# A triangular inverse by columns: terms summed by VectorE, or by TensorE in PSUM

### What is the reference?

```python
k_beta = k * beta[..., None]; v_beta = v * beta[..., None]
A = einsum('bhncd,bhnmd->bhncm', k_beta, k)
M = where(stril, A, 0.0) + eye(chunk)
u = solve_triangular(M, v_beta, lower=True)
w = solve_triangular(M, k_beta, lower=True)
def step(S, inp):                       # over the chunks
    u_i = u_i - w_i @ S
    attn = where(tril_incl, q_i @ k_i.T, 0.0)
    o_i = q_i @ S + attn @ u_i
    S = S + k_i.T @ u_i
```

### What does the change do?

Columns 0 to 3 stay on VectorE as they are. Ahead of them one new VectorE instruction (`scalar_tensor_tensor`) fills the entries just below the diagonal from column 4 on, which are minus nm times beta. Then, for j = 4 to 30:

- VectorE makes the terms of column j as before, into one of two buffers in turn, and signals TensorE.
- TensorE adds the terms of rows j+2 and below into sums in PSUM: matmuls with the identity as weights and the terms as moving operand, accumulating. The rows lie in six runs over five banks, so one step is one to six matmuls. The run whose bank VectorE reads in this step comes last, behind VectorE's finish.
- VectorE finishes one row, j+1: minus the sum in PSUM minus the newest terms. It waits for the sums of column j-1.
- The sums begin with minus what columns 0 to 3 left in rows 5 to 31 (`first_sums`, six matmuls with minus the identity, which POOL makes).

The subtraction over all rows below (L1855) is gone from column 4 on. The finished rows are turned in groups of four at fixed places between the sums, all through bank 5. The last rows are turned as 28 and 29, 30, 31; VectorE spreads row 30, ScalarE the others.

The products of queries 0 to 2 move ahead of the loop, with three buffers for the spread queries and 14 transposes of the identity behind the first two; product 3 comes behind the last turned row. ScalarE's copy of the values takes the place of POOL's. POOL scales Wo and masks groups 0 to 2 behind the first sums, inside the loop, and group 3 behind it. The 24 transposes ahead of the last rows are gone.

```diff
+                def sum_terms(j):
+                    pe.wait_ge(terms_ready, READY_BEFORE + j - ALONE + 1)
+                    being_read = run_of(j + 1)[3]
+                    runs = sorted((run for run in row_runs if run[1] > j + 2), key=lambda run: run[3] == being_read)
+                    for run in runs:
+                        if run[3] == being_read:
+                            pe.wait_ge(inv_done, j - ALONE + 2)
+                        start = max(run[0], j + 2)
+                        last = nc.tensor.matmul(summed_rows(run, start, run[1], j + 1), ident[:],
+                                                new_terms(j, start, run[1]), start=False, stop=True,
+                                                skip_group_check=True)
+                    last.then_inc(terms_summed, 1)
...
+                pe.wait_ge(nm_kept, QUADS)
+                query_gram(0)
+                stay_warm(STAY_WARM)
+                query_gram(1)
+                stay_warm(STAY_WARM)
+                query_gram(2)
+                first_sums()
+                for j in range(ALONE, CH - 2):
+                    sum_terms(j)
+                    if j in TURN_AFTER:
+                        k = TURN_AFTER[j]
+                        pe.wait_ge(inv_done, max(1, (k + 1) * ROWS - ALONE))
                         if k:
-                            pe.wait_ge(qk_kept, k)
-                        gram(k_t, queries, k, Q_GRAM_BANKS).then_inc(qk_done, 1)
-                pe.wait_ge(spread_on_act, 1)
-                for n in range(WARM_AGAIN):
-                    nc.tensor.transpose(ps[:, 0, 0:P], ident[:], ident[:])
...
+                            pe.wait_ge(spread_on_act, k)
+                        turn_rows(k, TURN_BANKS[k], range(k * ROWS, (k + 1) * ROWS))
...
+                query_gram(3)
...   # ScalarE
+                spread_queries(1)
+                keep_qk(0)
+                spread_queries(2)
+                keep_qk(1)
+                keep_qk(2)
+                act.wait_ge(n_turned, QUADS)
+                for which, part in enumerate((K_, V_)):
+                    nc.scalar.copy(key_value[:, :, :, which], qkv[:, :, part - 1]).then_inc(pairs_ready, 1)
...
+                spread(QUADS - 1, CH - 4, 2)
+                spread(QUADS + 1, CH - 1, 1)
+                keep_qk(3)
...   # POOL
-                g_.tensor_copy(key_value[:, :, :, 1], qkv[:, :, V_ - 1]).then_inc(pairs_ready, 1)
+                g_.tensor_scalar(minus_ident, ident[:], -1.0, 0.0, ALU.mult, ALU.add).then_inc(minus_made, 1)
+                pool.wait_ge(terms_summed, SUMMED_BEFORE + 1)
...
+                for g in range(GROUPS - 1):
+                    mask_queries(g)
...   # VectorE, columns from 4 on
+                    made.then_inc(terms_ready, 1)
+                    dve.wait_ge(terms_ready, READY_BEFORE + j - ALONE + 1)
+                    dve.wait_ge(terms_summed, SUMMED_BEFORE + j - ALONE + 1)
+                    V.scalar_tensor_tensor(inv[:, i, :, 0:j], summed_rows(run_of(i), i, i + 1, j)[:, 0], -1.0,
+                                           new_terms(j, i, i + 1)[:, 0, :, 0:j], ALU.mult, ALU.subtract) \
+                        .then_inc(inv_done, 1)
```

More of the change, by code:

```diff
@@ L220, in sem, with sem_again @@
             self.named[name] = self.ctx.enter_context(self.nc.semaphore(name))
+        return self.named[name]
+    def sem_again(self, name, earlier):
+        self.named[name] = self.named[earlier]
         return self.named[name]
@@ L1441, in delta_attention @@
         key_value = n_t[:].rearrange("p n h i -> p (n h i)").rearrange("p (n h a d) -> p n h a d", n=NCH, h=HH, a=2)
-        terms = core.after_proj[:, 0:8 * P]
+        terms = [core.after_proj[:, k * 8 * P:(k + 1) * 8 * P] for k in range(2)]
+        minus_ident = core.after_proj[:, 16 * P:17 * P]
+        minus_made, MINUS = sem("masks_order"), core.pool_count[0] + 1
+        row_runs = [(8, 16, 16, 0, 0), (24, 28, 32, 1, 0), (28, 32, 32, 2, 0), (16, 21, 24, 3, 0), (21, 24, 24, 4, 0),
+                    (1, 8, 8, 4, 288)]
+        TURN_BANKS = (5,) * 7 + (0, 3, 1)
+        TURN_AFTER = {8: 0, 10: 1, 13: 2, 17: 3, 21: 4, 25: 5, 28: 6}
+        ALONE, STAY_WARM = 4, 14
         y_part = core.after_proj[:, 8 * P:16 * P].rearrange("p (k n a f) -> p k n a f", k=2, n=2, a=HG)
@@ L1461, in delta_attention @@
         Q_GRAM_BANKS = (6, 7)
-        queries = core.after_proj[:, 8 * P:24 * P].rearrange("p (h n q i) -> p h n q i", h=H4, n=GROUP, q=G)
+        queries = [area[:, at:at + 16 * P].rearrange("p (h n q i) -> p h n q i", h=H4, n=GROUP, q=G)
+                   for at in (0, 2048, 4096, 8192)]
         queries_spread, qk_done, qk_kept = sem("queries_spread"), sem("qk_done"), sem("qk_kept")
@@ L1507, in w_rows, with run_of, summed_rows, new_terms @@
             return (w_t[:, 2 * p:2 * p + 2].rearrange("p n q i -> p (n q i)"), ps[:, W_BANKS[p % 2], 0:2 * P])
+        def run_of(i):
+            return [run for run in row_runs if run[0] <= i < run[1]][0]
+        def summed_rows(run, start, stop, width):
+            first, _, own, bank, at = run
+            size = (run[1] - first) * G * own
+            return (ps[:, bank, at:at + size].rearrange("p (i q c) -> p i q c", q=G, c=own)
+                    [:, start - first:stop - first, :, 0:width])
+        def new_terms(j, start, stop):
+            below = CH - 1 - j
+            return (terms[j % 2][:, 0:below * G * (j + 1)].rearrange("p (i q c) -> p i q c", q=G, c=j + 1)
+                    [:, start - j - 1:stop - j - 1])
         def spread_rows(r, count, side):
@@ L1541, in _, with query_gram @@
-                pe.wait_ge(spread_on_act, 1)
-                for n in range(WARM_AGAIN):
-                    nc.tensor.transpose(ps[:, 0, 0:P], ident[:], ident[:])
[L1544 to L1547, removed]
+                def query_gram(g):
+                    pe.wait_ge(queries_spread, g + 1)
+                    if g:
+                        pe.wait_ge(qk_kept, g)
+                    gram(k_t, queries[g], g, Q_GRAM_BANKS).then_inc(qk_done, 1)
@@ new lines, in first_sums @@
+                def first_sums():
+                    pe.wait_ge(minus_made, MINUS)
+                    pe.wait_ge(inv_done, 1)
+                    for run in sorted(row_runs, key=lambda run: run[0]):
+                        start = max(run[0], ALONE + 1)
+                        last = nc.tensor.matmul(summed_rows(run, start, run[1], ALONE), minus_ident[:],
+                                                inv[:, start:run[1], :, 0:ALONE], start=run[3] not in begun, stop=True,
+                                                skip_group_check=True)
+                        begun.add(run[3])
+                    last.then_inc(terms_summed, 1)
@@ new lines, in stay_warm @@
+                def stay_warm(count):
+                    for _ in range(count):
+                        nc.tensor.transpose(ps[:, TURN_BANKS[0], 0:P], ident[:], ident[:])
+                pe.wait_ge(nm_kept, QUADS)
[10 more added lines that the diff above has]
+                        pe.wait_ge(inv_done, max(1, (k + 1) * ROWS - ALONE))
+                        if k:
+                            pe.wait_ge(spread_on_act, k)
+                        turn_rows(k, TURN_BANKS[k], range(k * ROWS, (k + 1) * ROWS))
@@ L1549, in inverted @@
+                pe.wait_ge(inv_done, CH - 2 - ALONE)
+                turn_rows(QUADS - 1, TURN_BANKS[QUADS - 1], (CH - 4, CH - 3))
+                pe.wait_ge(inv_done, CH - 1 - ALONE)
+                turn_rows(QUADS, TURN_BANKS[QUADS], (CH - 2,))
+                pe.wait_ge(inv_done, CH - ALONE)
+                turn_rows(QUADS + 1, TURN_BANKS[QUADS + 1], (CH - 1,))
+                query_gram(3)
                 def inverted(p):
@@ L1579, in turn_w @@
                         kept(pe, w_on, p - 2)
+                    if p == 0:
+                        pe.wait_ge(qk_kept, GROUPS)
                     for i in range(2):
@@ L1683, in _, with spread_queries @@
                 a = nc.scalar.activation
+                def spread_queries(g):
+                    for h in range(H4):
+                        last = a(queries[g][:, h], q_t[:, g * GROUP:(g + 1) * GROUP], ACT.Copy,
+                                 scale=core.own_fourth[:, h:h + 1])
+                    last.then_inc(queries_spread, 1)
+                spread_queries(0)
                 act.wait_ge(zeroed, 1)
@@ L1689, in _, with spread @@
                 nc.scalar.copy(diagonal, beta_t[:].rearrange("p (q i) -> p q i", q=G)).then_inc(diagonal_set, 1)
-                act.wait_ge(n_turned, QUADS)
-                nc.scalar.copy(key_value[:, :, :, 0], qkv[:, :, K_ - 1]).then_inc(pairs_ready, 1)
-                def spread(k, bank, r, count):
+                def spread(k, r, count):
                     act.wait_ge(r_turned, k + 1)
-                    rows = ps[:, bank, 0:count * P].rearrange("p (r m) -> p r m", m=MAPS)
```

(30 more changed lines are left out.)

35 lines of the change are left out of this document (17 added, 18 removed).

### Where does the old version spend its time?

One profiled execution on the slowest core, in us unless ns is written; L12 is line 12 of the kernel. 1 busy time (PEld: TensorE's weight loads), 2 busy tenths in 40 slices (PEclk: granted clock), 3 DMA queues, 4 the chain that ended last, 5 costly groups with the idle time before them and its releaser, 6 DMA issues. The chain is left out here.

```text
span 463.4 us, 10174 instructions
## 1 busy us (share of the span) xinstructions
PE 343.5 (74%) x4008; PEld 268.4 (58%) x4008; DVE 323.1 (70%) x731; ACT 255.2 (55%) x526; POOL 100.1 (22%) x152
## 2 busy tenths in 40 slices
PE   0999789794779977242027789983999889888980
PEld 0644368684667866231026546663888777776880
DVE  4799998786625576999994466777997545442576
ACT  1879975448345784666223355665955336553341
POOL 6293000600000113200006400012047500001750
PEclk9999989977899999557558965896799979999995
DMA  7797100000000000000000000000002370222322
GB/s 224 233 355 243 64 0 1 0 2 0 0 1 3 2 4 2 0 1 1 0 0 3 3 4 4 3 3 1 1 11 92 110 232 0 92 92 91 92 82 91
DMA packets 18954, 24.84 MB, mean 54 GB/s; under 512 B 2582, under 2 KB 17068, under 8 KB 18860
## 3 DMA queue, kind: packets, MB, share of 16 engines
q1 hardware_dynamic: 17372, 19.99, 13.2%
q0 software_dynamic: 1536, 4.20, 2.8%
HBM read 18.02 MB, written 9.18 MB: 59 GB/s over the span
## 5 line engine op out<-in xcount | busy, mean ns | idle before, releaser
L1525 PE MATMUL ps<-ident,area 128*128 128x128 f32 x32 | 8.4, 414 | 40.3 <-DVE area L1855 40.3
L2413 POOL DMA_INDIRECT stored<-results_dram,slots x16 | 17.3, 1083 | 64.5 <-DMA results_dram<-stored 60.0
L1525 PEld LDWEIGHTS ps<-ident,area 128*128 128x128 f32 x32 | 5.5, 207 | 43.1 <-DVE area L1855 43.1
L1852 DVE TENSOR_TENSOR third<-area 128x124 f32<-128x124 f32 (+15 forms) x31 | 29.2, 943 | 1.1
L1855 DVE TENSOR_TENSOR area<-area,third 128x124 f32<-128x124 f32 (+15 forms) x31 | 27.9, 900 | 1.1
L1753 ACT COPY area<-third 32x128 f32<-32x128 f32 x64 | 18.9, 295 | 16.7 <-DVE third L1899 15.3
L2235 PE MATMUL ps<-routed_up,xm_r 128*128 x138 | 23.7, 310 | 4.7 <-DVE stored L2515 2.9
L2187 PE MATMUL ps<-xm_r,gate_r 128*128 128x512 f32 x96 | 25.9, 407 | 1.0 <-ACT stored L2337 0.7
L1697 ACT ACTIVATE area<-ps,own_side 128x512 f32<-128x512 f32 (+1 forms) x16 | 15.9, 1102 | 19.4 <-PE ps L1525 19.4
L2203 PE MATMUL ps<-down_r,hidden_r 128*128 128x256 f32 x192 | 25.7, 287 | 0.6 <-DVE xm L2530 0.4
L2203 PEld LDWEIGHTS ps<-down_r,hidden_r 128*128 128x128 f32 x192 | 24.9, 194 | 2.0 <-issue 0.7
(11 more groups left out here) (387 smaller groups left out, 988.6 us busy)
## 6 DMA issues: line engine op xcount, KB each, us to landing
stored<-in_L_ffn_sw_dram SPq DMA_DIRECT2D x3, 1024.0 KB
stored<-in_L_ffn_w_dram SPq DMA_DIRECT2D x1, 2048.0 KB
results_dram<-stored SPq DMA_DIRECT2D x2, 1024.0 KB, 4.4
stored<-rows_dram SPq DMA_DIRECT2D x1, 1920.0 KB, 10.2
x<-L_attn_hidden_state_dram SPq DMA_DIRECT2D x4, 256.0 KB, 4.5
out_dram<-x SPq DMA_DIRECT2D x4, 256.0 KB, 2.2
rows_dram<-L_attn_hidden_state_dram SPq DMA_DIRECT2D x1, 896.0 KB
stored<-rows_dram SPq DMA_DIRECT2D x1, 768.0 KB, 5.1
```

Source lines behind the costliest of these rows:

```text
L1525: last = nc.tensor.transpose(ps[:, bank, i * P:(i + 1) * P], inv[:, r].rearrange("p q c -> p (q c)"), ident[:])
L1852: link(V.tensor_tensor(part, rows.unsqueeze(3).to_broadcast([P, below, G, j + 1]), inv[:, j, :, 0:j + 1].unsqueeze(1).to_broadcast([P, bel ...
L2413: nc.gpsimd.indirect_dma_start(found[:, k, t, :], None, core.results_dram, bass.IndirectOffsetOnAxis(slots[:, k, t:t + 1], 0)) \
```

### How fast was the old version?

| | us |
|---|---|
| median of 3 runs | 465.0 (460.54 to 468.81) |
| profiled execution | 465.44 |
| its span, first to last instruction | 463.4 |
| TensorE busy in the span | 343.5 (74%) |
| VectorE busy | 323.1 (70%) |
| ScalarE busy | 255.2 (55%) |
| POOL busy | 100.1 (22%) |

### Faster or slower?

The edit saved 1.5% of the run time.

The changed kernel takes 457.23 us (median of 4 runs, 456.03 to 458.61) against 465.79 in the runs beside it: ratio 0.985, 95% interval 0.9802 to 0.9898. The forecast was 457.0. A second set gave 456.04 against 464.92, ratio 0.980 (0.9716 to 0.9885). The profiled execution took 456.03 us, span 453.9. Some executions of one kernel take several us longer than its others, and the one that was profiled for the copy alone (469.44 us) is of that kind, so only VectorE's times are read from it.

The account below looks back on a forecast made before the run. VectorE alone bounds 188 to 242 us. Places 189.95, 195.2, 234.2, +2.4 = 236.6, +3.5 = 240.1 against 248.46: 8.4 us less, 465.4 to 457 us; forecast 454 to 460, range 452 to 467.

Parts of the forecast that it names:

- Front: Columns 0 to 3: without POOL's value copy and its stalls, column 3 ends at 189.95 instead of 191.49; gain 1.5 us.
- The new wait: Before the first finish: first sums queue behind query products 0 to 2 until 195.2; VectorE stands for 4.5 us.
- Columns 4 to 30: Main loop: longest of three rules per column sums to 38.4 us; with adjustments 39.0 us from 195.2, to 234.2.
- The ring: Loop dependency: sum(j) before finish(j+1), then product(j+2), then sum(j+2); column 15 costs 1.73 us, against VectorE 1.51, TensorE 1.62.
- my three rules: Per loop column, the longest holds: VectorE alone (33.9 us in all), TensorE alone (31.6, with floor 33.5), or the ring.
- POOL: Six masks in the loop delay VectorE's products, 0 to 4.8 us in sum; the middle, 2.4, was taken.
- The end: Loop's end to next stage: again 3.5 us, now set by ScalarE's spreads, the last by slope 0.8 us; gain 0.
- The clock: TensorE's clock in the loop: expected 1.0 with perhaps one dip, held by 128-wide sums, grams and transposes.
- a free POOL: Rival, loop: POOL costs nothing and the ring's signals are shorter; 10.7 us less, 454.7; chance 0.17.
- the slow clock: Rival, loop: clock stays at half, sums double, slower than before, 490 us with all 27 columns; chance 0.13.
- the lock in full: Rival, loop: two-SBUF-input VectorE instructions wait fully for POOL, with later signals between engines; 459.5 to 464 us; chance 0.2.
- behind 248.46 I expect the same: From the next stage's first matmul (248.46 in the kernel before) onward, no change in time was expected.

Follow-up runs that it names:

- the copy alone: Kernel before the change, with only the value copy moved from POOL to ScalarE: 462.97 us against 463.06, ratio 1.002; loop 57.7 us instead of 59.2.
- the three repairs: Changed kernel with masks behind the loop, query product 2 late and rows 24 to 27 turned behind column 27: 451.14 us, ratio 0.976.
- with three buffers: Changed kernel with the next needed row's bank summed first and a third buffer for the terms: 454.47 us, ratio 0.980; stretch 53.7 us instead of 55.0.

### Why was the prediction right, step by step?

Places are counted from the first instruction of the stretch, as the prediction had them, with 0.6 us taken off the trace after.

| | forecast | measured |
|---|---|---|
| column 3 done | 189.95 | 190.1 |
| first finish | 195.2 | 194.9 |
| loop's end | 236.6 | 238.3 |
| next stage | 240.1 | 241.0 |

The loop's end came 1.7 us later than forecast, and 0.8 of that came back behind it: errors that partly cancel.

**Front.** Right in the loop, and shown: with the copy moved, the first product shrinks in either kernel. That these 1.5 us alone are worth time is not shown: in the kernel before, the same move left the time as it was.

**The new wait.** Right in place and size (4.05 us for 4.5), and shown to be one of order by product 2 placed late.

**Columns 4 to 30.** 39.0 us forecast; 40.3 with the masks out of the way (198.04 to 238.37 in that run). The mechanism holds, the size was 3% short. From one start to the next, 128 instructions of the sums between 205 and 240 took 26.9 us where 1.69 ns per column and matmul ask for 25.0. But 112 of them keep to that rule within 0.23 us in all. The excess lies at 16 starts of 0.06 us and more each, most of them at the beginning of a step (0.10 each in eight of them) or where the step waits for VectorE's product. So the rate was right, and what the sum left out lies at the seams between steps. The ring's share was 1.9 us by my three rules (38.4 less the 36.5 of the two engines alone); opening it gave 1.3, and 0.7 on top of the three repairs.

**POOL.** The mechanism was right, the term mis-sized: 2.4 taken, 3.0 measured in the loop. Products were longer by 4.6 us, nearly the whole upper bound of 4.8. The row I leaned on for the low end, scans under POOL, had POOL's short instructions of 131 elements beside it; a mask has 512. That this made the difference is argued, not tried. One mask of the changed kernel:

```profile
200.08 1.98 POOL L1895 TENSOR_TENSOR qk_t<-qk_t,upto 128x512 f32<-128x512 f32 x1
```

It ended at 202.06, 1.12 us after the product before it (200.94), and the next product ended at 202.94, 0.88 us after the mask. Alone, a mask takes 1.27 us and that product 1.02, so each had nearly all of its own time still ahead of it when the other ended. The Trainium skill's exclusive lock (SBUF — State Buffer, Who interferes with whom) is what this trace shows.

**The end.** 3.5 us forecast, 2.7 measured: ScalarE's spreads do end last, but they started 0.9 us ahead of the loop's end, and the last two were shorter than my slope.

**The clock.** 1.00 throughout, as forecast; what held it ahead of the first sums is shown by taking the transposes out. Of the rivals, a free POOL fell, the slow clock fell, and the lock in full came true in the products without the time that I gave it, since 1.6 of its 4.6 us had cover and the rest of the program was shorter.

**What I had at nothing.** The step "behind 248.46 I expect the same" failed: the rest was 2.5 us shorter in this profile, and 1.1 to 4.7 us shorter in the other kernels built on it. The clock in the scan was at half for 24 us before and for some 14 us here; why it came back earlier was not tried and stays open. This time differs between kernels that are the same behind the loop, 21 us with three buffers and 14 in the changed kernel, and there is one profile of the kernel before, so the 2.5 us can't be put down to the change. The agreement within 0.3 us of the median is thus partly luck: the stretch gave 7.5 us instead of 8.4, and the rest made up for it.

### What carries over to other kernels?

When work moves from a full engine to an idle one, price the ring between the two and the new engine's floor per instruction, not only the work that leaves: 26 us of subtractions went, and columns 4 to 30 became 10 us shorter (53.4 to 43.4), or 13 with the masks out of the way (40.3). Put into the loop's own queues and shared ports only what the loop needs next: a query product ahead of the first sums and masks beside the products cost 3 us each. The masks were free behind the loop; product 2 was free only beside the masks, and cost 1.2 us without them. TensorE's clock is part of the price: transposes in its idle time ahead of the loop were worth 3.6 us of it.

### What did the runs show of the hardware that was not expected?

VectorE's products and POOL's masks, each with two operands in SBUF, alternate and both pay: products of 0.89 to 1.16 us took 1.69 to 1.88, masks of 1.24 took 1.88, counted from one to the next. VectorE's finish with one operand in PSUM, in the same stretch, kept its 0.18 to 0.20 us.

With the clock at half, TensorE worked on the first sums and the next columns without a gap from 194.5, and the clock came back at 205; in the kernel before, 24 transposes in a row had brought it back by 246.
